# A four-layer attention and feed-forward kernel: shorter inverse roots, token normalisation partly on ScalarE, and token turns moved

## The edit

The shift of the bit guess is folded into its multiplication, the first step is of higher order, and one Newton step follows: nine linked operations in place of twelve. `normalise_on_scalar` computes `x * rstd + shift` on ScalarE for six groups (two in each paired attention, one in the narrow attention, one at the end of the masked feed-forward); `give_shift` adds one VectorE operation for each. In the paired attentions the low heads of most steps go behind the maxima and subtraction of the next step; the token turn stands behind `value(m, 0)`, has bank 4 instead of an output bank, and is split straight from the bank into high (ScalarE) and low (VectorE); the inverse roots of the last turn start one step earlier. In the narrow attention the turn's low split stands between the maxima and their subtraction, and a key projection goes behind the turn. Elsewhere root operations change place.

```diff
@@ class TokenScales
-        self.link(dve, vector.tensor_scalar(bits, var.bitcast(I32), 1, None, ALU.arith_shift_right))
-        self.link(dve, vector.tensor_scalar(r.bitcast(I32), bits, -1.0, ROOT_GUESS, ALU.mult, ALU.add))
+        self.link(dve, vector.tensor_scalar(r.bitcast(I32), var.bitcast(I32), -0.5, ROOT_GUESS, ALU.mult, ALU.add))
+        self.link(dve, vector.scalar_tensor_tensor(out=newton, in0=r, scalar=SQUARE_SHARE, in1=r, op0=ALU.mult,
+                                                   op1=ALU.mult))
+        self.link(dve, vector.tensor_tensor(newton, newton, var, ALU.mult))
+        self.link(dve, vector.scalar_tensor_tensor(out=newton, in0=newton, scalar=-1.25 / SQUARE_SHARE, in1=newton,
+                                                   op0=ALU.add, op1=ALU.mult))
+        self.link(dve, vector.scalar_tensor_tensor(out=r, in0=newton, scalar=1.875, in1=r, op0=ALU.add, op1=ALU.mult))
+    def give_shift(self, dve, i):
+        c, tiles = self.c, slice(i * G, (i + 1) * G)
+        c.nc.vector.scalar_tensor_tensor(out=c.shift[:, tiles], in0=c.stats[:, tiles, 0], scalar=-1.0,
+                                         in1=c.rstd[:, tiles], op0=ALU.mult, op1=ALU.mult)\
+            .then_inc(*self.shifted.add())
     def roots(self, dve, i, twice=False):
         self.guess_roots(dve, i, twice)
-        for _ in range(NEWTON_STEPS):
-            self.newton_step(dve, i)
+        self.newton_step(dve, i)
+def normalise_on_scalar(nc, act, c, j, shifted, xh_ready, xt_done):
+    act.wait_ge(*shifted)
+    act.wait_ge(*xt_done.at(j))
+    for t in range(j % NG * G, j % NG * G + G):
+        last = nc.scalar.activation(c.xh[:, t % G, :], c.x[:, t, :], ACT.Identity, scale=c.rstd[:, t:t + 1],
+                                    bias=c.shift[:, t:t + 1])
+    last.then_inc(*xh_ready.add())
@@ paired_attention, tensor
-    xt_bank, next_xt_bank, last_y_bank = c.bank[2], c.bank[5], c.bank[4]
+    xt_bank, next_xt_bank, last_y_bank = c.bank[4], c.bank[5], c.bank[4]
             projection(m, 3)
-            if turns_tokens(i, k):
-                pe.wait_ge(*head_lo.at(2 * n))
-                transpose_group(nc, pe, c, xt_bank, i + 1, xh_ready, xt_done)
...
             value(m, 0)
+            if turns_tokens(i, k):
+                pe.wait_ge(*P_kept.at(4 * m + 3))
+                transpose_group(nc, pe, c, xt_bank, i + 1, xh_ready, xt_done)
...
-            if turns_tokens(i, k):
-                pe.wait_ge(*xT_ready.at(i + 2))
             if n >= 0:
                 output(pe, n, 0)
@@ paired_attention, scalar
-            if turns_tokens(i, k):
-                keep_transposed(nc, act, c, xt_bank, i + 1, (i + 1) % 2, xt_done, xT_ready)
             if m:
                 exponentials(m - 1)
+            if m == NS - 1:
+                normalise_on_scalar(nc, act, c, NG, scales.shifted.at(2), xh_ready, xt_done)
+            if turns_tokens(i, k):
+                keep_high_tokens(nc, act, c, xt_bank, i + 1, (i + 1) % 2, xt_done, xT_ready)
...
+            if m == 2:
+                normalise_on_scalar(nc, act, c, 1, scales.shifted.at(1), xh_ready, xt_done)
@@ paired_attention, vector
+        heads_first = Q + 1, NS - 1
                 if m == 2:
                     scales.roots(dve, NG - 1)
+                    scales.give_shift(dve, NG - 1)
                 if m == NS - 1:
-                    scales.roots(dve, NG - 2)
+                    scales.newton_step(dve, NG - 2)
+                    scales.give_shift(dve, NG - 2)
+                if m >= 3 and m - 1 not in heads_first:
+                    keep_low_heads(dve, n - 1)
+                totals(m - 1)
                 if turns_tokens(i, k):
-                    split_transposed(nc, dve, c, i + 1, (i + 1) % 2, xT_ready, xT_split)
-                totals(m - 1)
+                    keep_low_tokens(nc, dve, c, xt_bank, i + 1, (i + 1) % 2, xT_ready, xT_split)
...
-            if m == 2:
-                normalise_group(nc, dve, c, 1, xh_ready, xt_done)
-            if m == NS - 1:
-                normalise_group(nc, dve, c, NG, xh_ready, xt_done)
-            if n >= 0:
+            if m == NS - 2:
+                scales.guess_roots(dve, NG - 2)
+            if m in heads_first:
                 keep_low_heads(dve, n)
@@ narrow_attention, tensor and scalar
-            if m + LEAD < NS:
+            if m + LEAD < NS and m != Q - 1:
...
                 transpose_group(nc, pe, c, xt_bank, 1, xh_ready, xt_done)
+                pe.wait_ge(*head.k_stacked.at(m + LEAD))
+                head.project_k(pe, m + LEAD)
                 pe.wait_ge(*xT_split.at(4))
...
+            if m == 3:
+                normalise_on_scalar(nc, act, c, 1, scales.shifted.at(1), xh_ready, xt_done)
             if LEAD <= m + 1 < NS:
                 head.mask_on_scalar(act, m + 1)
+            if m == 3:
+                keep_high_tokens(nc, act, c, xt_bank, 1, 1, xt_done, xT_ready)
@@ masked_ffn, scalar and vector
         keep_relu(NG - 1, G - 1)
+        normalise_on_scalar(nc, act, c, NG, scales.shifted.at(1), xh_ready, xt_done)
         keep_high_tokens(nc, act, c, xt_bank, NG, 0, xt_done, xT_ready)
...
         keep_first(NG - 1, G - 2)
-        normalise_group(nc, dve, c, NG, xh_ready, xt_done)
         keep_first(NG - 1, G - 1)
```

More of the change, by code:

```diff
@@ L25 @@
 WHOLE = 1.5 * 2 ** 23
-NEWTON_STEPS = 3
+SQUARE_SHARE = (3 / 8) ** 0.5
 class Core:
@@ L53, in __init__ @@
         self.var_eps, self.newton = sb("var_eps", [P, G]), sb("newton", [P, G])
-        self.root_bits = sb("root_bits", [P, G], I32)
+        self.shift = sb("shift", [P, NT])
         self.once, self.again = sb("once", [P, G]), sb("again", [P, G])
@@ L374, in __init__ @@
         self.c, self.linked, self.count = c, sem("scales_linked"), 0
+        self.shifted = sem("scales_shifted")
     def link(self, dve, ins):
@@ L383, in guess_roots @@
         tiles = slice(i * G, (i + 1) * G)
-        var, bits, r = c.var_eps[:, :], c.root_bits[:, :], c.rstd[:, tiles]
+        var, newton, r = c.var_eps[:, :], c.newton[:, :], c.rstd[:, tiles]
         if twice:
@@ L468, in wide_attention @@
     ctx_in, ctx_rounded, ctx_ready = [sem(f"ctx_in{g}") for g in range(NG)], sem("ctx_rounded"), sem("ctx_ready")
-    first_scales = TokenScales(c, lambda name: first_linked)
+    first_scales = TokenScales(c, lambda name: first_linked if name == "scales_linked" else None)
     def straight(group):
@@ L1024, in prepare_on_vector @@
         if m >= 4:
-            self.keep_low(dve, (0, 1, 3, 6)[m - 4], (1, 3, 6, 6)[m - 4])
+            self.keep_low(dve, (0, 2, 4, 6)[m - 4], (2, 4, 6, 6)[m - 4])
 def paired_attention(c, tag, weights, following, heads, dh, scale):
@@ L1584, in mask_on_scalar, with softmax @@
                                   scale=self.raw["mask"][0:self.ROWS, 3:4]).then_inc(*self.act_masked.add())
-    def softmax(self, dve, n):
+    def softmax(self, dve, n, between=lambda: None):
         slot = n % 2
@@ L1591, in softmax @@
             .then_inc(*self.max_ready.add())
+        between()
         dve.wait_ge(*self.max_ready.at(n + 1))
@@ L1882, in scalar @@
                 exponentials(m - 1)
+            if m == 3:
+                normalise_on_scalar(nc, act, c, 1, scales.shifted.at(1), xh_ready, xt_done)
             if LEAD <= m + 1 < NS:
                 head.mask_on_scalar(act, m + 1)
+            if m == 3:
+                keep_high_tokens(nc, act, c, xt_bank, 1, 1, xt_done, xT_ready)
             if m + LEAD < NS:
                 head.keep_k(act, m + LEAD)
-            if m == 3:
-                keep_high_tokens(nc, act, c, xt_bank, 1, 1, xt_done, xT_ready)
             if q_after(m):
@@ L1901, in softmax @@
                 dve.wait_ge(*T_done.at(2 * n - 2))
-            head.softmax(dve, n)
+            if n == Q - 1:
+                head.softmax(dve, n, lambda: keep_low_tokens(nc, dve, c, xt_bank, 1, 1, xT_ready, xT_split))
+            else:
+                head.softmax(dve, n)
         for m in range(NS):
@@ L1913, in vector @@
                 softmax(m)
+            if m == 2:
+                scales.roots(dve, NG - 1)
+                scales.give_shift(dve, NG - 1)
             if m < Q and m + LEAD < NS:
                 head.stack_k(dve, m + LEAD)
-            if m == Q - 1:
-                keep_low_tokens(nc, dve, c, xt_bank, 1, 1, xT_ready, xT_split)
             if q_after(m):
@@ L1924, in vector @@
                 scales.moments(dve, NG - 1)
[L1925 to L1929, removed]
     return Stage(nc, tensor, scalar, vector, gpsimd=gpsimd, sync=sync, rest=Rest())
@@ L2521, in vector @@
                 if a == 5:
-                    scales.newton_step(dve, NG - 1)
-                    scales.newton_step(dve, NG - 1)
-                if a == 6:
                     normalise_group(nc, dve, c, 1, xh_ready, xt_done)
@@ L2769, in vector @@
         knot(0, 2)
-        scales.guess_roots(dve, NG - 1)
-        scales.newton_step(dve, NG - 1)
         weighted(0, 1)
```

(5 more changed lines are left out.)

## The computation

```python
def _layernorm(x, axis=-1, eps=1e-05):
    m = jnp.mean(x, axis=axis, keepdims=True)
    v = jnp.var(x, axis=axis, keepdims=True)
    return (x - m) / jnp.sqrt(v + eps)
...
    x = x + _L0_xattn_ref(_layernorm(x), ctx_768, ...)   # 8 heads of 128
    x = x + _L0_ffn_ref(_layernorm(x), ...)              # ternary experts
    x = x + _L1_xattn_ref(_layernorm(x), ctx_768, ...)   # 16 heads of 8
    x = x + _L1_ffn_ref(_layernorm(x), ...)              # piecewise-linear GELU
    x = x + _L2_xattn_ref(_layernorm(x), ctx_768, ...)   # 16 heads of 64
    x = x + _L2_ffn_ref(_layernorm(x), ...)              # masked
    x = x + _L3_xattn_ref(_layernorm(x), ctx_768, ...)   # 16 heads of 64
    x = x + _L3_ffn_ref(_layernorm(x), ...)              # gated experts
```

## The kernel as it stood

| | |
|---|---|
| time, median of 3 (lowest, highest) | 540.91 us (539.79, 542.95) |
| profiled execution: time, span of the slowest core | 541.11 us, 539.5 us |
| TensorE matmul busy | 463.0 us (86%) |
| VectorE busy | 405.1 us (75%) |
| ScalarE busy | 294.0 us (54%) |
| GpSimd busy | 175.2 us (32%) |

### Profiler output for the unedited kernel

The page is one execution under the profiler, slowest core; times in us unless marked ns, Lnnn a source line. Parts: engine busy times, 40 slices in busy tenths (PEclk is TensorE's granted clock), DMA queues, the critical chain, the costliest instruction groups (busy, mean ns, idle before and its releaser), DMA issues. The chain is left out here.

```text
span 539.5 us, 12048 instructions; the slowest of 8 cores (533.2 to 539.5 us)
## 1 busy us (share of the span) xinstructions
PE 463.0 (86%) x4906; PEld 363.9 (67%) x4906; DVE 405.1 (75%) x882; ACT 294.0 (54%) x485; POOL 175.2 (32%) x139
## 2 busy tenths in 40 slices
PE   3998799999859886878899879769999959987996
PEld 3765679997748743446788667657777747675885
DVE  3789976676975956987976687786978698878663
ACT  2563264575736573925768544445687445453542
POOL 0221212737752222401131122440245221363553
PEclk9999899999876978999999999999999999998999
DMA  8600222000000000002000002206100000000000
GB/s 221 224 1 1 45 71 70 0 1 1 2 1 1 2 1 1 0 15 75 1 5 1 1 2 68 70 2 218 37 2 1 3 1 3 1 2 0 0 21 19
DMA packets 6932, 16.10 MB, mean 30 GB/s; under 512 B 1823, under 2 KB 3295, under 8 KB 6622
## 3 DMA queue, kind: packets, MB, share of 16 engines
q1 hardware_dynamic: 6878, 15.34, 9.8%
HBM read 14.81 MB, written 0.52 MB: 28 GB/s over the span
## 5 line engine op out<-in xcount | busy, mean ns | idle before, releaser
L1102 POOL TENSOR_TENSOR probL<-probL,invL 128x1024 f32<-128x1024 f32 x16 | 30.5, 1904 | 127.8 <-DVE invL L1397 127.8
L2290 POOL TENSOR_TENSOR h_loM<-hM,h_hiM 126x512 fp32r<-126x512 f32 x28 | 36.4, 1301 | 44.0 <-ACT h_hiM L2415 43.9
L1344 ACT ACTIVATE projL<-bank 128x512 f32<-128x512 f32 x64 | 38.0, 599 | 18.4 <-PE bank L1147 9.3
L2031 PEld LDWEIGHTS bank<-w2T,hM 128*128 128x128 f32 x288 | 34.5, 192 | 2.3 <-ACT hM L2092 0.6
L2031 PE MATMUL bank<-w2T,hM 128*128 128x128 f32 x288 | 35.2, 276 | 0.0
L2092 ACT ACTIVATE hM<-bank,ahead_scales 128x512 f32<-128x512 f32 x36 | 23.4, 684 | 18.5 <-PE bank L361 18.3
L2010 POOL TENSOR_TENSOR accM<-accM,partM 128x512 f32<-128x512 f32 x16 | 21.4, 1337 | 30.8 <-DVE partM L2116 27.9
L2496 DVE TENSOR_TENSOR tM<-bank,siluM 126x512 f32<-126x512 f32 x28 | 19.3, 690 | 16.0 <-PE bank L361 12.2
L1147 PEld LDWEIGHTS bank<-projL 64*64 64x64 f32 x1024 | 18.1, 134 | 19.1 <-issue 14.0
L1575 POOL TENSOR_TENSOR k_masked<-k_stack,ahead_second 96x512 fp32r<-96x512 f32 x24 | 24.9, 1057 | 17.3 <-DVE k_stack L1548 17.3
L1147 PE MATMUL bank<-projL 64*64 64x64 f32 x1024 | 22.1, 223 | 9.0 <-DVE probL L1389 9.0
(11 more groups left out here) (312 smaller groups left out, 1443.0 us busy)
## 6 DMA issues: line engine op xcount, KB each, us to landing
ahead_second<-in_L0w SPq DMA_DIRECT2D x2, 1152.0 KB, 13.4
ahead_second<-in_L3gate SPq DMA_DIRECT2D x1, 882.0 KB
ahead_second<-in_L3up SPq DMA_DIRECT2D x1, 882.0 KB
ahead_second<-in_L3down SPq DMA_DIRECT2D x1, 882.0 KB
ahead_second<-in_L3owner SPq DMA_DIRECT2D x1, 661.5 KB
x<-in_x SPq DMA_DIRECT2D x2, 256.0 KB, 6.3
wqL<-in_L0wq SPq DMA_DIRECT2D x1, 512.0 KB, 5.8
woL<-in_L0wo SPq DMA_DIRECT2D x1, 512.0 KB, 9.6
```

The costliest lines, as they stand in the source:

```text
L1102: nc.gpsimd.tensor_tensor(segments(prob[:, n % 2, :]), segments(prob[:, n % 2, :]), per_segment(inv[:, n % 2, :]), ALU.mult).then_inc(*pro ...
L1344: nc.scalar.activation(proj[:, u, :], bank[f"P{u}"][:, :], ACT.Copy, scale=scale if u % 2 == 0 else 1.0).then_inc(*P_kept.add())
L2031: last = nc.tensor.matmul(y_bank[ex % NY][:, t * D:(t + 1) * D], h[:, (n + j) % NH, t * P:(t + 1) * P], W2[:, 2 * ex + j, :], start=(t == ...
L2290: nc.gpsimd.tensor_tensor(h_lo[:, a % SLOTS, :], h[:, a % 3, :], h_hi[:, a % SLOTS, :].bitcast(F32), ALU.subtract).then_inc(*lo_ready.add())
```

## Measured

Faster: a run takes 2.6% less time than it did.

The changed kernel takes 527.97 us (527.37 to 528.70) beside 541.93 us of the kernel before on the same chips: a ratio of 0.9742, 95% interval 0.9704 to 0.9779, or 14 us. The profiled execution of the changed kernel took 528.44 us, with a span of 527.1 us (539.5 before).

A forecast was written before the change was run, and what follows sets the result against it. The prediction took TensorE to set the pace, held up now and then by VectorE. Its terms, 5.5 + 3 + 2 - 3 = 7.5 us of gain, gave 533.5 us, with a range of 527 to 540 us.

The forecast's parts named there:

- The roots at the token turns: Root chains: three of twelve linked operations go, 0.20 us each, 0.6 us a chain; about five chains before last turns: 3 us.
- The other moves at the turns: Paired attentions' earlier chain, normalisations leaving VectorE at their ends, narrow attention's turn: perhaps 2 us more of 16.3 us of waits.
- The subtraction: Paired attentions' score subtraction, which frees the score banks: most of TensorE's 9.0 us in seven waits goes, say 5.5 us.
- the first turn of the third layer: There 2.56 us leaves VectorE's queue and 1.28 us goes behind the subtraction, more than TensorE's 1.42 us gap.
- ScalarE's give-back: New work on ScalarE, the normalisations moved there, gives back about 3 us of the gains.
- the rival of the forecast: Six groups of four normalisations on ScalarE delay projections and exponentials, at most 14 us; kernel about 545 us; slower 0.07.
- The narrow attention: Its turn, no longer kept on VectorE behind the stacking, shares in perhaps 2 us with the paired attentions' moves.

## Looking back

### Why the prediction was right, with its terms mis-sized

The prediction was faster, 533.5 us; measured were 527.97 us. The direction and the mechanism held (TensorE waits less for VectorE), the size was about half: 7.5 us forecast, 14 measured. That the forecast came as near as this owes something to luck, as its terms were off to both sides: too low by 6 us of waits at the token turns (where TensorE transposes normalised tokens), too high by 2.9 us at the score subtraction (of the maxima, which frees the score banks), and 3 us taken off for ScalarE that nothing shows to be lost.

**The main cause.** TensorE waited less for VectorE. On the slowest core its waits for normalised tokens (`xh`) fell from 16.3 to 5.3 us and those for the score subtraction from 9.0 to 6.4 us, 13.6 us together, beside a span shorter by 12.4 us and a time shorter by 14 us. The largest part that a run shows by itself is the nine-operation roots: with nothing else changed the kernel took 535.9 us (ratio 0.9883), 6.3 us less. In the profiled executions, from the second token turn to the last, the medians of the eight cores are 445.7 us before, 439.4 with the short roots alone and 434.5 with the whole change. Of the last 4.9 us the narrow attention's new order gave most: that attention took 59.9 us before, 58.9 with the short roots and 55.3 with the change. The two paired attentions together gave 1.6 us over the short roots. How these parts add up to the other 7.7 us of time, which goes by the slowest core, is not shown.

**The roots at the token turns, forecast at 3 us, measured 6.3 us of time and 7.6 us of waits.** This is the term that was missed by most. The prediction charged 0.6 us a chain, three operations of 0.20 us, at five chains. With nothing but the short roots the waits for normalised tokens fell at seven turns of the profiled core, from 16.3 to 8.7 us in all: at four of them by the 0.6 us or the smaller wait that was there (0.46 to 0.59 us), at three by more (1.2, 2.3 and 3.1 us); at two they rose, by 1.2 us together. But the 3.1 us, at the fourth layer's last turn, are not all gain: TensorE's granted clock in the 12 us ahead of that turn was 0.72 in place of 1.00, it came to the turn later, and the stretch became 0.6 us shorter.

**The other moves at the turns, forecast at 2 us, measured 3.4 us of waits.** These are the roots started a step earlier, the normalisations that left VectorE, and the turns at other places. With the short roots in place the waits for normalised tokens were 8.7 us, with the whole change 5.3. With the old paired attention put back they were 6.2 us, with the normalisation back on VectorE 6.7 us. The prediction read the waits as one total, and not turn by turn: one, in the piecewise feed-forward, fell from 1.2 us to none with the short roots and is 1.8 us in the changed kernel.

**The subtraction, forecast at 5.5 of 9.0 us, measured 2.6 us.** At the first turn of the third layer the forecast was exact: the 1.42 us of wait went (with the low heads put back it stayed gone: that the normalisation left VectorE was enough there). Elsewhere, low heads placed behind the maxima do save their own 1.2 us a step, since putting them back at the end of each step took the waits from 6.4 to 10.0 us and the time to 535.4 us. But the saving was spent in part on other work: in the fourth layer a step that split one piece of the gated weights (the feed-forward's, prepared ahead) now splits two ahead of the maxima and still waits 1.84 us, where the kernel before waited 1.2 us. The prediction left that line of the change out. It is also why the old paired attention costs more in the changed kernel than it did before: two pieces and two low heads stand ahead of the maxima there, the wait is 3.0 us, and the fourth layer's attention took 85.6 us in the median of the cores, 3.6 us more than the same function with one piece at that step and the short roots. In time that run lost 6.8 us (0.9867 in place of 0.9742).

**ScalarE's give-back, forecast at 3 us, was not found.** The 24 normalisations there take 9.9 us in all, 486 ns each and overlapping, and no wait of TensorE for ScalarE's other work grew. With all six groups back on VectorE the kernel takes 529.7 us (0.9763), not resolved from the changed kernel. So the rival of the forecast, up to 14 us of delay on ScalarE, was not seen either.

**The narrow attention.** The prediction had only a share of 2 us for it. Its two stretches, up to its mid turn and from there to its end turn, became 3.0 and 1.5 us shorter; 0.6 us of the first came with the short roots alone. The larger part is an operation's neighbour: with the roots behind the stacking of the keys again, where GpSimd masks those keys, three root operations of 0.16 us take 1.03, 0.96 and 0.96 us beside GpSimd's multiplications, and the first stretch is 3.1 us longer. In the whole time that loss is not resolved (0.9749 beside 0.9742, with overlapping intervals), nor is that of the whole old narrow attention put back (0.9766), though its two stretches are 3.9 us longer in the trace.

The Trainium skill's page "SBUF — State Buffer", section "Who interferes with whom", says that a VectorE instruction in a two-port mode contends with GpSimd for a shared port pair, one with two SBUF inputs with a GpSimd instruction that reads SBUF, and that the later one is blocked until the other has finished. The trace agrees: each held-up operation takes about as long as one multiplication (3.03 us for three). No run tried other operations in their place, so the ports as the reason rest on the page.

**What the clock did.** In the second half of the fourth layer's attention the kernel before took the same time at either mean clock. Windows of two cores of the kernel before and then of two of the changed one (window, us, busy of PE, PEld, DVE, ACT, POOL, granted clock, DMA share, GB/s):

```profile
385.21:438.09 52.88, 44.38 (x814) 35.65 (x812) 42.44 (x67) 33.78 (x57) 19.70 (x11) 1.00 0.01 2
386.62:439.68 53.06, 47.45 (x813) 38.44 (x812) 40.71 (x67) 33.77 (x57) 19.70 (x11) 0.94 0.01 2
```

```profile
379.78:426.40 46.62, 42.79 (x776) 34.34 (x775) 37.34 (x57) 32.86 (x58) 17.74 (x10) 1.00 0.01 2
381.85:432.89 51.04, 47.57 (x776) 38.49 (x774) 36.14 (x58) 33.20 (x59) 19.12 (x11) 0.88 0.01 2
```

Before, 3.1 us more of TensorE's time at the lower clock went into its idle time. After, less idle time is left, and the core on which the clock fell to its lower level, 1.2 GHz, for a part of the stretch takes 4.4 us longer for the same instructions. The windows of the two kernels do not hold the same work: 38 of the matmuls now run ahead of the mid turn, where these windows start. So the gain is read from the whole attention: 82.3 to 78.4 us on the core that kept 2.4 GHz, and 82.3 to 81.3 us in the median of the eight. Part of the gain is given back there, by an amount that differs from core to core.

What TensorE did before it fell: it waited for the subtraction at the step that splits the gated weights. On the slower of the two cores of the changed kernel, the 3 us up to the end of that wait and the 5 us from 1.5 us behind it:

```profile
396.50:399.50 3.00, 1.16 (x5) 0.61 (x5) 2.96 (x4) 1.80 (x5) 0.00 (x0) 1.00 0.00 0
...
401.00:406.00 5.00, 5.00 (x75) 4.22 (x75) 2.72 (x4) 2.41 (x5) 3.44 (x2) 0.50 0.01 3
```

In the kernel before, where this wait was 1.2 us, the clock stayed at 2.4 GHz behind it on all eight cores. In the changed kernel, with 1.84 us, it fell behind it on five of eight; with the low heads put back, or the old paired attention, 3.0 us each, on fifteen of sixteen. That the longer wait is what lowers it is likely and not shown, as no run changed this wait alone; why it fell on one core and not on another was not tried.

### What to carry to other kernels

Size a chain that gates a turn by reading that turn: from the event that starts it to the row that ends the wait, with everything queued between. Check a wait that fell against the length of its stretch, and see that the change did not move the rows that cut it. Put small dependent operations where GpSimd is idle, or ahead of the work that starts it; and put what only frees a later buffer behind what frees the next one. When waits go, expect TensorE's granted clock to matter where it did not before.

### What the hardware showed that was not expected

A 128x4 operation of 0.16 us took 0.96 to 1.03 us beside a GpSimd multiplication of 1.01 us, and four 128x128 normalisations, 1.11 us by themselves, took 2.56 and 3.52 us beside GpSimd's work. On ScalarE four took 1.64 to 1.66 us at each place in the timelines read, beside GpSimd's work or not.
